# Attention over 64 query entries in another order: large entries first, small ones set between large ones

## The diff under test

The entries are taken in the order of a list, `ORDER`. The position in it, not the number of the entry, indexes queries, sums, ticks and output rows; the host lays out the core's rows in this order and puts the results back. Where the ticks told small entries from others by `e >= 12`, they now do by `ORDER[e] < 4`, and a few ticks are kept from running backwards. The numbers of batches, matmuls, exponentials and bytes stay the same.

```diff
+ORDER = (list(range(20, 32)) + [32, 33, 16, 34, 35, 17, 36, 37, 18, 38, 39, 19]
+         + [40, 12, 41, 13, 42, 14, 43, 15] + [44, 9, 45, 10, 46, 11, 47]
+         + [48, 8, 49, 7, 50, 6, 51, 5] + [52, 4, 53, 54, 55, 3] + [56, 2, 57, 1, 58, 0, 59]
+         + list(range(60, 64)))
 def n_batches(e):
-    return e // 2 + 1
+    return ORDER[e] // 2 + 1
...
-BATCHES = [(e, [j for j in (2 * b, 2 * b + 1) if j <= e]) for e in range(NENT) for b in range(n_batches(e))]
+BATCHES = [(e, [j for j in (2 * b, 2 * b + 1) if j <= ORDER[e]]) for e in range(NENT) for b in range(n_batches(e))]
...
-            add.append(first + 2 * i + 1)
+            add.append(max(first + 2 * i + 1, add[-1] if add else 0))
             continue
-        a = max(last_batch(k), den[SUMS[k - NRED][0]] if k >= NRED else 0)
+        a = max(last_batch(k), den[SUMS[k - NRED][0]] if k >= NRED else 0, add[-1] if add else 0)
         add.append(a)
         if k == SUMS_BY[e + 1] - 1:
-            d = max(a + (6 if e >= 12 else 4), den[-1] + 1 if e else 0)
+            short = min(ORDER[e:e + 2]) < 4
+            d = max(a + (4 if short else 6), den[-1] + 1 if e else 0)
             den.append(d)
-            inv.append((d, d + 1) if e >= 12 else (d, d))
+            inv.append((d, d if short else d + 1))
...
         if b == FIRST_BATCH[e] and e >= 1:
-            t = max(t, copy[e - 1] + (4 if e >= 12 else 2))
+            t = max(t, copy[e - 1] + 4)
         pv.append(max(t, pv[-1] if b else 0))
         if b + 1 == FIRST_BATCH[e + 1]:
-            copy.append(max(pv[b] - (e >= 12), INV_TICK[e - 1][1] if e else 0))
+            copy.append(max(pv[b] - 1, INV_TICK[e - 1][1] if e else 0))
...
-                    if e % 4 == 0 and e in tiles:
-                        t.wait_ge(d_k, e // 4 + 1)
-                        t.wait_ge(a_vt, e // 4 + 1)
+                    own = ORDER[e]
+                    if own % 4 == 0 and own in tiles:
+                        t.wait_ge(d_k, own // 4 + 1)
+                        t.wait_ge(a_vt, own // 4 + 1)
...
-            "xown": np.ascontiguousarray(xu[i::8].reshape(1024, D)), "xt": xt, "wqh": wqh, "wkvh": wkvh,
+            "xown": np.ascontiguousarray(xu[i::8][ORDER].reshape(1024, D)), "xt": xt, "wqh": wqh, "wkvh": wkvh,
...
-        out[:, i] = np.asarray(res.results[i]["out"]).reshape(64, 16, D)
+        out[ORDER, i] = np.asarray(res.results[i]["out"]).reshape(64, 16, D)
```

More of the change, by code:

```diff
@@ L45 @@
 EXPERT_AT = {QUARTER_UNIT[4 * tt + 3] + 2: tt for tt in range(8)}
+ORDER = (list(range(20, 32)) + [32, 33, 16, 34, 35, 17, 36, 37, 18, 38, 39, 19]
+         + [40, 12, 41, 13, 42, 14, 43, 15] + [44, 9, 45, 10, 46, 11, 47]
+         + [48, 8, 49, 7, 50, 6, 51, 5] + [52, 4, 53, 54, 55, 3] + [56, 2, 57, 1, 58, 0, 59]
+         + list(range(60, 64)))
+assert sorted(ORDER) == list(range(NENT))
 def n_batches(e):
-    return e // 2 + 1
+    return ORDER[e] // 2 + 1
 FIRST_BATCH = [sum(n_batches(x) for x in range(e)) for e in range(NENT + 1)]
 NBATCH = FIRST_BATCH[NENT]
-BATCHES = [(e, [j for j in (2 * b, 2 * b + 1) if j <= e]) for e in range(NENT) for b in range(n_batches(e))]
+BATCHES = [(e, [j for j in (2 * b, 2 * b + 1) if j <= ORDER[e]]) for e in range(NENT) for b in range(n_batches(e))]
 POS = [sum(2 * ((n_batches(x) + 1) // 2) for x in range(e)) + i for e in range(NENT) for i in range(n_batches(e))]
@@ L73, in sums_of @@
 def sums_of(e):
-    n, first = (e + 1) // 4, FIRST_BATCH[e]
+    n, first = (ORDER[e] + 1) // 4, FIRST_BATCH[e]
     parts = max(1, (n + 3) // 4)
@@ L79, in sums_of @@
         size = n // parts + (i < n % parts)
-        rest = (e + 1) % 4 if i == parts - 1 else 0
+        rest = (ORDER[e] + 1) % 4 if i == parts - 1 else 0
         out.append((e, first, size, rest >= 2, rest % 2 == 1))
@@ L171, in late_tick @@
     return NEARLY + (tick - WINDOW_0) // WINDOW, (tick - WINDOW_0) % WINDOW
+for b, (n, tiles) in enumerate(BATCHES):
+    for j in tiles:
+        g = j // 4
+        assert g < NEARLY or b >= WINDOW_0 + (g - NEARLY) * WINDOW + VALUE_COPY_AT + 4
 NBUF = 3
@@ L612, in scores @@
                     free_buffer("scores", b)
-                    if e % 4 == 0 and e in tiles:
-                        t.wait_ge(d_k, e // 4 + 1)
-                        t.wait_ge(a_vt, e // 4 + 1)
+                    own = ORDER[e]
+                    if own % 4 == 0 and own in tiles:
+                        t.wait_ge(d_k, own // 4 + 1)
+                        t.wait_ge(a_vt, own // 4 + 1)
                     for i, j in enumerate(tiles):
                         to = big[BUF["scores", b]][:, i * 512:(i + 1) * 512]
-                        masks = [m for m, on in ((padneg, j == 0), (diagneg, j == e)) if on]
+                        masks = [m for m, on in ((padneg, j == 0), (diagneg, j == own)) if on]
                         ins = t.matmul(to, key_tile(j), qr[:, 4096 + e * 512:4096 + (e + 1) * 512],
@@ L633, in weighted @@
                         ins = t.matmul(ppv, value_tile(j), u_t(b, 1, i),
-                                       start=(j == 0), stop=(j == e))
+                                       start=(j == 0), stop=(j == ORDER[e]))
                     ins.then_inc(p_pv, 1)
```

## The computation

```python
def attn(x, wq, wk, wv, wo):          # x: 1 x 8192 x 4096, 32 heads of 128, one key and value head
    q = (x @ wq).reshape(B, T, 32, 128)
    k = x @ wk
    v = x @ wv
    scores = einsum('bqhd,bkd->bhqk', q, k) / sqrt(128)
    scores = where(causal, scores, -inf)
    out = einsum('bhqk,bkd->bqhd', softmax(scores), v).reshape(B, T, 4096)
    return out @ wo

x = x + attn(layernorm(x), wq, wk, wv, wo)
x = x + ffn(layernorm(x))             # base matmul 4096 x 4096 plus 8 experts of rank 16, top 2
```

## Where the time went without the edit

| | us |
|---|---|
| time, median of 3 runs (lowest to highest) | 2821.99 (2820.09 to 3293.84) |
| the profiled execution's own time | 2820.01 |
| its span, slowest core (core 3) | 2818.5 |
| TensorE busy | 2696.1 (96%) |
| VectorE busy | 1552.9 (55%) |
| ScalarE busy | 1422.3 (50%) |
| exponentials (L811), first and last start | 654.3 and 1857.6 |

### One profiled run, no edit

One profiled execution on the slowest core, in us unless ns is written; L12 is line 12 of the kernel. 1 busy time (PEld: TensorE's weight loads), 2 busy tenths in 40 slices (PEclk: granted clock), 3 DMA queues, 4 the chain that ended last, 5 costly groups with the idle time before them and its releaser, 6 DMA issues.

```text
span 2818.5 us, 42118 instructions; the slowest of 8 cores (2799.9 to 2818.5 us)
## 1 busy us (share of the span) xinstructions
PE 2696.1 (96%) x13151; PEld 1204.5 (43%) x13151; DVE 1552.9 (55%) x2220; ACT 1422.3 (50%) x1570; POOL 126.5 (4%) x245
## 2 busy tenths in 40 slices
PE   3999999998899999999999999998999998999999
PEld 2444444443343444434343434343444454544444
DVE  6676666766888877776868676641212233312111
ACT  6443334334798999999999999930000121100000
POOL 0000000000000000000000001000100000011000
PEclk8999999999999999999999999999999999999999
DMA  9977767656030303021120202449677679399822
GB/s 269 150 114 123 124 105 133 120 96 105 1 61 1 61 1 61 16 46 29 32 46 16 45 1 42 79 83 186 150 166 167 163 185 219 93 171 186 183 77 68
DMA packets 77030, 280.05 MB, mean 99 GB/s; under 512 B 8720, under 2 KB 9104, under 8 KB 62864
## 3 DMA queue, kind: packets, MB, share of 16 engines
q0 software_dynamic: 33616, 176.24, 36.7%
q1 hardware_dynamic: 38592, 84.33, 10.0%
q10 hardware_dynamic: 4608, 16.78, 2.0%
HBM read 417.89 MB, written 33.55 MB: 160 GB/s over the span
## 4 chain that ended last, share of the span: by engine, by line
PE 78%; DMA 8%; DVE 6%; issue 4%; ACT 4%; DVEq 0%; SPq 0%; ACTq 0%; POOL 0%; POOLq 0%
PE big L702 27%; PE big L523 13%; PE bank L633 13%; PE big L619 13%; DMA xres<-xown 3%; ACT uring L811 3%; PE bank L585 2%; DMA qr<-xown 2%; PE big L500 2%; PE big L502 2%; PE bank L576 2%; DMA xres<-x2scr 1%; DMA wq<-wqh 1%; PE big L641 1%; DVE kwork L1012 1%
## 5 line engine op out<-in xcount | busy, mean ns | idle before, releaser
L811 ACT ACTIVATE uring<-big,shift 128x1024 bf16<-128x1024 f32 (+1 forms) x1056 | 1091.8, 1120 | 98.7 <-PE big L619 79.6
L619 PE MATMUL big<-qr,KV 128*128 128x512 bf16 x2080 | 632.8, 381 | 20.3 <-ACT uring L811 9.9
L702 PE MATMUL big<-xnT,qr 128*128 128x512 bf16 x2816 | 619.4, 380 | 7.6 <-DVE xsum L1183 7.5
L633 PE MATMUL bank<-uring,KV 128*128 128x512 bf16 x2080 | 605.0, 380 | 18.5 <-DVE praw L1052 17.7
L523 PE MATMUL big<-xnT,wq 128*128 128x512 bf16 x2048 | 458.6, 382 | 10.8 <-DMA wq<-wqh 5.5
L702 PEld LDWEIGHTS big<-xnT,qr 128*128 128x128 bf16 x2816 | 275.1, 98 | 338.2 <-issue 12.6
L1183 DVE TENSOR_TENSOR xsum<-big,xres 128x512 f32<-128x512 f32 x128 | 88.5, 691 | 566.3 <-PE big L709 212.6
L619 PEld LDWEIGHTS big<-qr,KV 128*128 128x128 bf16 x2080 | 189.4, 98 | 315.1 <-issue 133.1
L633 PEld LDWEIGHTS bank<-uring,KV 128*128 128x128 bf16 x2080 | 201.7, 98 | 273.3 <-issue 37.1
L523 PEld LDWEIGHTS big<-xnT,wq 128*128 128x128 bf16 x2048 | 200.5, 99 | 253.9 <-issue 22.8
L1012 DVE TENSOR_TENSOR kwork<-kwork,uring 128x2048 bf16<-128x2048 bf16 x204 | 249.5, 1223 | 66.4 <-ACT uring L811 63.7
(11 more groups left out here) (142 smaller groups left out, 1820.8 us busy)
## 6 DMA issues: line engine op xcount, KB each, us to landing
wq<-wqh POOLq DMA_DIRECT2D x32, 1024.0 KB, 11.2
xnT<-xt POOLq DMA_DIRECT2D x32, 1024.0 KB, 8.1
xnT<-woh POOLq DMA_DIRECT2D x48, 512.0 KB, 23.1
xnT<-wbh POOLq DMA_DIRECT2D x40, 512.0 KB, 24.6
qr<-xown SPq DMA_DIRECT2D x8, 2048.0 KB, 21.5
qr<-xt POOLq DMA_DIRECT2D x16, 1024.0 KB, 9.8
xe<-xt POOLq DMA_DIRECT2D x16, 1024.0 KB, 10.3
xres<-xown SPq DMA_DIRECT2D x64, 256.0 KB, 8.5
```

What stands on the lines that cost most here:

```text
L619: ins = t.matmul(to, key_tile(j), qr[:, 4096 + e * 512:4096 + (e + 1) * 512], start=True, stop=not masks)
L633: ins = t.matmul(ppv, value_tile(j), u_t(b, 1, i), start=(j == 0), stop=(j == e))
L702: ins = t.matmul(yps[n % NB], raw3[:, tt, c * 128:(c + 1) * 128], ws[s % 3][:, c * 512:(c + 1) * 512], start=(c == 0), stop=(c == 31 and s ...
L811: s.activation(u_t(b, len(tiles)), big[BUF["scores", b]][:, 0:n], AF.Exp, bias=shift[:], scale=SCALE).then_inc(a_exp, 1)
```

## Measured

Change in run time: +1.2%.

The changed kernel takes 2858.88 us (median of 24 runs, lowest 2852.95) against 2822.82 us (24 runs, lowest 2819.33). The ratio is 1.0123 with a 95% interval of 1.0116 to 1.0130: it is slower by about 35 us, where 15 us less had been forecast.

What follows compares the result with a forecast made beforehand. Attention was taken as bound by TensorE from 754 us on, its start waiting for VectorE's chain. Gain 24 us less 3 and 8 us, put at 13 to 16 us, made 2822 about 2807 us, range 2796 to 2824 us.

Steps and rivals of the forecast that it cites:

- gross gain 24 us: First 100 us of attention: its 360 matmuls at the later 0.211 us each take 76 us instead of 100.
- The filling of the pipeline and the earlier need for late x: Start of attention: pipeline still fills, and first late quarters of x are wanted sooner; estimated cost 3 us.
- twenty small entries cost 0.4 us each, 8 us: Between large entries: each small entry's copy of praw precedes the next weighted sum, costing 0.4 us, 8 us together.
- The other side: Strongest counter-case: twenty small entries each stall TensorE 1.2 us, 24 us, plus 3 us start and clock dips; about 2830 us.
- few dips of the clock: Part of the counter-case ending at about 2830 us: some drops of the clock, given no size of their own.
- The change takes no matmul away: Whole change: no matmul, exponential or sum is removed; small entries only move and entries of 11 to 16 batches replace them.
- Net 24 - 11 = 13 us to 16 us: Whole kernel: gross gain 24 us less costs of 3 and 8 us, taking 2822 to about 2807 us.

## Afterwards

### Why the prediction was wrong

The main cause of the slower time: 12 entries of 1 to 6 batches were moved from the start of attention, where they held TensorE up among themselves, into the stretch in which TensorE had nearly no idle time. Each ends within 6 batches of a large entry, so that two ends follow on each other. Between ticks 51 and 930 the kernel lost 60.0 us (991.9 to 1051.9 us), and the start gave back only 29.5 us (85.2 to 55.7 us). With entries 12 to 19 in a block and only 0 to 11 set between the large ones, 49.5 us of the loss stayed. With 0 to 11 left in front and only 12 to 19 spread it was 1.2 us; 9.3 us come only when both are moved.

Point by point:

- *The start is held up by VectorE's chain for 14 small entries, and large entries there bring TensorE to its later rate; gross gain 24 us.* Right, and too small: the start became 29.5 us shorter after all costs, where 24 less 3 us was counted. The waits for `praw` up to tick 51 went from 9.8 to 1.5 us, and the granted clock in the first 100 us of attention from 0.93 to 1.00 (core 5). That VectorE set this stretch is shown too: with its attention work on an eighth of the columns the old order took 62.8 us there instead of 85.2 us.
- *The filling of the pipeline and the earlier need for late x cost 3 us.* A little small: all of TensorE's waits in the first 51 ticks of the changed kernel come to 5.0 us, and none is for a load of x.
- *Spread over a stretch in which VectorE has a quarter of its time free, twenty small entries cost 0.4 us each, 8 us.* This is the step that failed. The average was right: VectorE is busy 783 of 1052 us there, as it was 756 of 992 us before. But the spare quarter isn't where it is needed. Around a short entry VectorE was busy 10 of 11 us (sums and copy of the large entry, two squares, sums of the short one, inversion and normalisation of the large one), and the copy that TensorE needed came last. Shared among the 20 entries the 60 us are 3 us each; the 12 short ones, with the 12 ticks behind each, hold 44.2 us, 3.7 us each.
- *The other side: a stall of 1.2 us for each small entry, ending at 2830 us.* The mechanism was the right one, and the size again too small. It counted one wait for `praw` per entry. In the trace of the changed kernel those waits are up to 2.4 us long and come to 21.4 us for 9.5 us before. On top of them the waits for the denominators' buffer grew from 2.2 to 16.6 us and those for exponentials from 6.3 to 13.7 us. The "few dips of the clock" came as well, six of them, with 9.7 us.
- *The change takes no matmul away.* True, and none is added to the kernel; but 19 more fall into ticks 51 to 930, 4 us, which the sum left out.
- *Net 24 - 11 = 13 us to 16 us.* The terms give 13 us, or 2809 us; for the 16 us no term stands.

How the 60 us divide is half settled. With VectorE's attention work on an eighth of its columns in both orders, the changed one loses 28.3 us instead of 60.0 us in these ticks: 32 us are shown to be VectorE's time. Cutting only 63 of the 64 squarings of late x, which belong to no entry's end, from 2048 to 128 columns gave 19.7 us; what it would give the old order was not measured. Of the 28.3 us, 4 us are the added matmuls, and the ticks around the moved entries hold all the rest. With TensorE's steps drawn in by two ticks as well, 20.1 us were left and the changed order gained 1.8 us, so holding back weighted sums is not the bulk of it. That the dependent chain itself (denominators of the large entry, normalisation, the one `praw` buffer, the copy of the short entry) makes the rest fits the waits but stays argued. No run had a second `praw` buffer, which would test it.

### What to carry to other kernels

An engine that is 75% busy on average takes moved work for nothing only if the work ahead of its consumer fits into the slack at that place. So count what the engine must do between two given steps of one pass (here 10 us, from the last sum of a large entry to the copy of the short one behind it, which the table of ticks sets 7 ticks of 1.1 us apart), not its share over the stretch. Work that stalls a stretch that is badly used anyway can be cheaper there than in the best-filled one: with 4 ends of entries instead of 13 the start gave back 29.5 us, and with 56 instead of 47 the stretch behind it lost 60.0 us. The Trainium skill, "Perfetto Trace Analysis", section "Optimizing Scalar/DVE Operations", says that where VectorE isn't saturated but causes bubbles on other engines, breaking up its instructions may help; the trace here has such bubbles at 75% busy, and no run here broke instructions up.

### What the runs showed of the hardware

A wait of TensorE can cost more than its length. Windows of core 5 of the changed kernel around one wait of 2.39 us for `praw`, and the weighted sums behind it:

```profile
1301.00:1304.00 3.00, 2.83 (x14) 1.01 (x11) 2.55 (x5) 3.00 (x4) 0.00 (x0) 1.00 0.00 0
1304.00:1306.50 2.50, 0.17 (x1) 0.00 (x0) 2.40 (x5) 2.45 (x3) 0.00 (x0) 1.00 0.00 0
1306.50:1309.50 3.00, 2.94 (x8) 1.19 (x9) 1.05 (x1) 0.00 (x0) 0.00 (x0) 0.54 0.00 0
```

```profile
1306.56 2.56 PE L648 MATMUL bank<-uring,KV 128*128 128x512 bf16 x6 [2.39 <-DVE praw L1067]
```

After the wait the granted clock is 0.54, which is the lower of its two levels (1.2 GHz) for nearly all of the window, and six matmuls take 2.56 us, where six took 1.45 us behind the wait of 2.33 us that ended at 1369.74 us, at a clock of 1.00. The Trainium skill, "TensorE: Matmul & The Clock Gate", section "Wait — 56ns, not 53.3ns?", gives 426.7 ns from start to start at the low level and 215.7 ns at the high one for 512 columns; the trace agrees, with 0.43 and 0.216 us. The stretches behind the start, before and changed:

```profile
731.00:1723.00 992.00, 968.41 (x4693) 412.40 (x4692) 755.77 (x936) 927.39 (x910) 14.25 (x27) 1.00 0.16 30
```

```profile
703.00:1755.00 1052.00, 987.05 (x4712) 415.21 (x4711) 782.71 (x988) 929.22 (x911) 14.25 (x27) 0.99 0.15 28
```

Before the change the clock never falls there. In the changed kernel it is at the lower level six times, from 1122, 1232, 1307, 1409, 1515 and 1652 us on, each time at a wait of TensorE of 1.6 to 2.6 us; at three other waits, of 2.4, 2.3 and 2.8 us (ending at 944, 1370 and 710 us), it stays up. The matmuls in these six places took 9.7 us longer than at the usual distance, so about 10 us of the 60 us were lost in this way. With VectorE's attention work on an eighth of its columns the changed order had one such place, 1.7 us.
